# Gated cross-attention and ternary feed-forward block: input loads cut and ordered by tile, and engine orders to match

## What was changed

The input tiles are listed in `LOADS`, one string to a load, and laid out in DRAM and on the chip in that order, with a semaphore for each load. x of a batch is loaded with c of an earlier batch and t of one earlier still. The load of batches 6 and 7 is split; w1 follows the load with x7, and w2 stands ahead of the load with c7 and t7. The waits name the tile that the instruction reads. The order of instructions on GpSimd, ScalarE, VectorE and TensorE is changed, and with it the ring of PSUM banks. The instructions themselves, but for the loads, stay the same.

```diff
+
+LOADS = ["x0", "x1", "c0", "c1 x2", "t0 x3", "t1 c2 x4", "t2 c3 x5", "t3 c4 x6", "t4 c5 x7", "t5 c6 t6", "c7 t7"]
...
-    RING = "M0 T0 M1 U0 T1 U1 U2 U3 U4 U5 U6 U7 T2 U8 U9 T3 U10 U11 U12 U13 U14 U15".split()
+    RING = "M0 T0 U0 M1 T1 U1 U2 U3 U4 U5 U6 U7 T2 U8 U9 T3 U10 U11 U12 U13 U14 U15".split()
...
+        tiles = " ".join(LOADS).split()
+        col_of = {name: HDR + i * N for i, name in enumerate(tiles)}
+        load_of = {name: i for i, names in enumerate(LOADS) for name in names.split()}
...
-        def batch_wait(engine, b):
-
-            engine.wait_ge(b_in[min(b - 2, 4)], 16)
+        def wait_for(engine, name):
+
+            engine.wait_ge(acts_in[load_of[name]], 16)
...
-            def load(c0, c1, done):
-                sp.dma_start(a_sb[:, c0:c1], acts[:, c0:c1]).then_inc(done, 16)
-
-            load(HDR, HDR + N, x_in[0])
-            load(HDR + N, HDR + 2 * N, x_in[1])
-            load(HDR + 2 * N, HDR + 3 * N, c_in[0])
-            load(HDR + 3 * N, HDR + 6 * N, c_in[1])
-            load(HDR + 6 * N, HDR + 9 * N, b_in[0])
-            load(HDR + 9 * N, HDR + 12 * N, b_in[1])
-            load(HDR + 12 * N, HDR + 15 * N, b_in[2])
-            load(HDR + 15 * N, HDR + 18 * N, b_in[3])
+            def load(i):
+                names = LOADS[i].split()
+                cols = slice(col_of[names[0]], col_of[names[-1]] + N)
+                sp.dma_start(a_sb[:, cols], acts[:, cols]).then_inc(acts_in[i], 16)
+
+            load(0)
+            load(1)
+            load(2)
+            load(3)
+            load(4)
+            load(5)
+            load(6)
+            load(7)
+            load(8)
             sp.dma_start(w1_sb[:, 0:HALF], w1[:, 0:HALF]).then_inc(w1_in[0], 16)
             sp.dma_start(w1_sb[:, HALF:WCOLS], w1[:, HALF:WCOLS]).then_inc(w1_in[1], 16)
-            load(HDR + 18 * N, HDR + 24 * N, b_in[4])
+            load(9)
             sp.dma_start(w2_sb[:, :], w2).then_inc(w2_in, 16)
+            load(10)
...
-            gate_half()
             rstd_x(0, 1)
             rstd_x(1, 2)
+            gate_half()
             rstd_x(2, 3)
             q_of(2)
             rstd_x(3, 4)
             q_of(3)
             rstd_x(4, 6)
             q_of(4)
+            q_of(5)
             rstd_x1(0)
-            q_of(5)
             z_of(0)
             z_of(1)
             rstd_x(6, 8)
             q_of(6)
-            q_of(7)
             rstd_x1(1)
             z_of(2)
             z_of(3)
+            q_of(7)
+            gated_bias()
             mask(1, 0)
             mask(1, 1)
             rstd_x1(2)
-            gated_bias()
             z_of(4)
             z_of(5)
             x1b_of(0)
-            x1b_of(1)
+            gate_negative()
             rstd_x1(3)
             z_of(6)
             z_of(7)
-            gate_negative()
+            x1b_of(1)
...
-                if b < 2:
-                    act_e.wait_ge(c_in[1], 16)
-                else:
-                    batch_wait(act_e, b)
+                wait_for(act_e, f"t{b}")
...
             scale_cT(0)
             tanh(0)
             scale_cT(1)
+            scale_cT(2)
             tanh(1)
-            scale_cT(2)
+            tanh(2)
             scale_cT(3)
-            tanh(2)
             scale_cT(4)
+            tanh(3)
+            abs_sum(0, 0)
+            abs_sum(0, 1)
             scale_cT(5)
-            abs_sum(0, 0)
-            tanh(3)
-            abs_sum(0, 1)
             tanh(4)
+            tanh(5)
+            z_hi(0)
             abs_sum(1, 0)
-            tanh(5)
             abs_sum(1, 1)
-            z_hi(0)
+            scale_cT(6)
             tanh(6)
-            scale_cT(6)
-            tanh(7)
             scale_cT(7)
+            z_hi(1)
             gelu(0)
-            z_hi(1)
             gelu(1)
             gelu(2)
+            tanh(7)
...
-                    dve.wait_ge(x_in[b], 16)
-                else:
-                    batch_wait(dve, b)
...
             stats_x(0)
             stats_x(1)
             q_of(0)
+            stats_x(2)
             q_of(1)
-            stats_x(2)
             stats_x(3)
             stats_x(4)
+            stats_x(5)
             residual1(0)
-            stats_x(5)
+            stats_x(6)
             stats_x1(0)
             residual1(1)
             stats_x1(1)
+            stats_x(7)
             residual1(2)
             stats_x1(2)
-            stats_x(6)
-            stats_x(7)
             residual1(3)
+            stats_x1(3)
             threshold(0)
-            stats_x1(3)
             mask(0, 0)
-            mask(0, 1)
             ternary(0, 0)
             z_lo(0)
+            mask(0, 1)
+            ternary(0, 1)
+            threshold(1)
             residual1(4)
-            threshold(1)
-            ternary(0, 1)
+            residual1(5)
             stats_x1(4)
-            residual1(5)
+            z_lo(1)
             act_rest(0)
-            z_lo(1)
             stats_x1(5)
+            residual1(6)
             act_rest(1)
+            act_rest(2)
             ternary(1, 0)
-            act_rest(2)
             act_rest(3)
             ternary(1, 1)
-            residual1(6)
+            residual1(7)
             act_rest(4)
-            residual1(7)
             stats_x1(6)
             stats_x1(7)
...
+            residual2(1)
             act_rest(10)
-            residual2(1)
+            act_rest(11)
             residual2(2)
-            act_rest(11)
             act_rest(12)
+            act_rest(13)
             residual2(3)
-            act_rest(13)
             act_rest(14)
+            act_rest(15)
             residual2(4)
-            act_rest(15)
...
+                wait_for(pe, f"c{b}")
+                if b >= 2:
...
@@ -621,27 +616,27 @@
             pv(0)
             scores(2)
             pv(1)
+            scores(3)
             pv(2)
-            scores(3)
+            pv(3)
             scores(4)
-            pv(3)
             mean(0)
             scores(5)
+            transposes(0)
             pv(4)
-            transposes(0)
             pv(5)
             scores(6)
+            up(0)
             mean(1)
-            scores(7)
-            up(0)
             transposes(1)
             up(1)
+            scores(7)
             up(2)
             pv(6)
             up(3)
-            pv(7)
             up(4)
             up(5)
+            pv(7)
             up(6)
             up(7)
...
+            down(3)
             up(14)
             up(15)
-            down(3)
...
-    ctxT = ctx.transpose(0, 2, 1).reshape(B, N // P, P, D).transpose(2, 0, 1, 3).reshape(P, B, N)
-    cols = [head, x[0], x[1]]
-    for b in range(2):
-        cols += [ctx[b], ctxT[:, b]]
-    for b in range(2, B):
-        cols += [x[b], ctx[b], ctxT[:, b]]
+    ctxT = ctx.transpose(0, 2, 1).reshape(B, N // P, P, D).transpose(0, 2, 1, 3).reshape(B, P, N)
+    source = {"x": x, "c": ctx, "t": ctxT}
+    cols = [head] + [source[name[0]][int(name[1])] for name in " ".join(LOADS).split()]
```

More of the change, by code:

```diff
@@ L65, in flamingo_gated_block @@
         gates = a_sb[:, 0:2]
-        x_at = [HDR, HDR + N] + [HDR + 3 * b * N for b in range(2, B)]
-        c_at = [HDR + 2 * N, HDR + 4 * N] + [HDR + (3 * b + 1) * N for b in range(2, B)]
+        tiles = " ".join(LOADS).split()
+        col_of = {name: HDR + i * N for i, name in enumerate(tiles)}
+        load_of = {name: i for i, names in enumerate(LOADS) for name in names.split()}
         def x_of(b):
-            return a_sb[:, x_at[b]:x_at[b] + N]
+            return a_sb[:, col_of[f"x{b}"]:col_of[f"x{b}"] + N]
         def c_of(b):
-            return a_sb[:, c_at[b]:c_at[b] + N]
+            return a_sb[:, col_of[f"c{b}"]:col_of[f"c{b}"] + N]
         def cT_of(b):
-            return a_sb[:, c_at[b] + N:c_at[b] + 2 * N]
+            return a_sb[:, col_of[f"t{b}"]:col_of[f"t{b}"] + N]
         def b1_of(j):
@@ L135, in flamingo_gated_block @@
         head_in = sem("head_in")
-        x_in = [sem(f"x_in{b}") for b in range(2)]
-        c_in = [sem(f"c_in{b}") for b in range(2)]
-        b_in = [sem(f"b_in{i}") for i in range(5)]
+        acts_in = [sem(f"acts_in{i}") for i in range(len(LOADS))]
         w1_in = [sem("w1_in0"), sem("w1_in1")]
@@ L398, in stats_x @@
             def stats_x(b):
-                if b < 2:
-                    dve.wait_ge(x_in[b], 16)
-                else:
-                    batch_wait(dve, b)
+                wait_for(dve, f"x{b}")
                 nc.vector.bn_stats(stats1[:, b, :], x_of(b)).then_inc(stats1_done, 1)
```

## The computation

```python
def reference(x, ctx, g_xattn, g_ffn, w1, b1, w2, b2):
    q = layernorm(x)                                   # over the 256 columns, eps 1e-5
    s = sigmoid(einsum('bdn,bdm->bnm', q, ctx) / sqrt(128))
    x = x + tanh(g_xattn) * einsum('bvn,bnm->bvm', ctx, s)
    z = layernorm(x)
    w1q, w2q = ternary(w1), ternary(w2)                # clip(round(w / mean|w|), -1, 1)
    h = gelu(einsum('bsd,fd->bsf', z, w1q) + b1)       # f = 1024
    return x + tanh(g_ffn) * (einsum('bsf,df->bsd', h, w2q) + b2)
```

## The kernel as it stood

| what | value |
|---|---|
| time, median of 3 runs (lowest to highest) | 62.48 us (62.22 to 64.01) |
| the profiled execution: its time, its span | 62.04 us, 60.1 us |
| granted TensorE clock | 1.00 of full speed |
| TensorE (PE) matmul busy | 52.7 us, 88% |
| VectorE (DVE) / ScalarE (ACT) / GpSimd (POOL) busy | 37.2 / 39.3 / 36.0 us |
| TensorE busy in 5.30 to 22.30 us | 14.38 of 17.00 us |
| TensorE busy in 22.30 to 33.50 us | 10.32 of 11.20 us |
| TensorE busy in 33.50 to 47.90 us | 14.40 of 14.40 us |

### One profiled run, no edit

The page is one execution under the profiler, slowest core; times in us unless marked ns, Lnnn a source line. Parts: engine busy times, 40 slices in busy tenths (PEclk is TensorE's granted clock), DMA queues, the critical chain, the costliest instruction groups (busy, mean ns, idle before and its releaser), DMA issues.

```text
span 60.1 us, 1089 instructions
## 1 busy us (share of the span) xinstructions
PE 52.7 (88%) x349; PEld 45.9 (76%) x349; DVE 37.2 (62%) x81; ACT 39.3 (65%) x94; POOL 36.0 (60%) x64
## 2 busy tenths in 40 slices
PE   2999986999980996899999899999999999999920
PEld 0434745776850885899999799999999999999910
DVE  1074357891999399697979995738476408840330
ACT  2610791889319969989999929499989999200000
POOL 6047068889789989999998998999900000000000
PEclk9999999999999999999999999999999999999999
DMA  0879999999920000000000000002003100222012
GB/s 0 192 174 372 366 394 321 360 443 433 429 98 0 0 0 5 5 0 11 0 0 5 0 0 0 0 0 87 11 0 125 49 0 0 87 87 87 33 55 87
DMA packets 3029, 6.49 MB, mean 108 GB/s; under 512 B 464, under 2 KB 1872, under 8 KB 2896
## 3 DMA queue, kind: packets, MB, share of 16 engines
q1 hardware_dynamic: 2880, 6.42, 29.9%
q10 hardware_dynamic: 144, 0.01, 0.2%
HBM read 5.38 MB, written 1.05 MB: 107 GB/s over the span
## 4 chain that ended last, share of the span: by engine, by line
PE 40%; POOL 22%; DMA 16%; SPq 8%; DVE 6%; issue 4%; POOLq 0%; DVEq 0%
PE bank L612 26%; DMA a_sb<-in_acts 16%; PE bank L592 13%; POOL large L250 12%; SPq L171 6%; POOL q_sb L215 5%; POOL z_sb L244 3%; DVE w2q L446 2%; PE bank L579 1%; DVE stats L403 1%; DVE out_sb L465 1%; SPq L181 1%; SPq L182 1%; DVE x L415 1%; DVE mv L405 1%
## 5 line engine op out<-in xcount | busy, mean ns | idle before, releaser
L592 PE MATMUL bank<-zT_hi,w1q 128*128 128x256 f32 x64 | 16.1, 292 | 0.0
L612 PE MATMUL bank<-w2q,act_hi 128*128 128x256 f32 x64 | 15.7, 285 | 0.2 <-DVE x L415 0.2
L612 PE MATMUL bank<-w2q,act_lo 128*128 128x256 f32 x64 | 15.5, 283 | 0.0
L592 PE MATMUL bank<-zT_lo,w1q 128*128 128x256 f32 x64 | 15.4, 280 | 0.0
L341 ACT ACTIVATE act_hi<-bank,a_sb 128x256 fp32r<-128x256 f32 x32 | 13.9, 508 | 1.4 <-PE bank L592 1.2
L344 ACT ACTIVATE bank<-bank,a_sb 128x256 f32<-128x256 f32 x32 | 13.7, 494 | 0.0
L458 DVE TENSOR_TENSOR act_lo<-bank,act_hi 128x512 fp32r<-128x512 f32 x16 | 10.8, 684 | 4.3 <-ACT bank L344 4.1
L612 PEld LDWEIGHTS bank<-w2q,act_hi 128*128 128x128 f32 x64 | 12.1, 189 | 0.4 <-issue 0.4
L612 PEld LDWEIGHTS bank<-w2q,act_lo 128*128 128x128 f32 x64 | 12.1, 190 | 0.0
L592 PEld LDWEIGHTS bank<-zT_hi,w1q 128*128 128x128 f32 x64 | 12.1, 188 | 0.1
L592 PEld LDWEIGHTS bank<-zT_lo,w1q 128*128 128x128 f32 x64 | 12.1, 188 | 0.1
(11 more groups left out here) (42 smaller groups left out, 59.5 us busy)
## 6 DMA issues: line engine op xcount, KB each, us to landing
a_sb<-in_acts SPq DMA_DIRECT2D x5, 384.0 KB, 5.3
w_sb<-in_w SPq DMA_DIRECT2D x1, 1152.0 KB, 11.4
w_sb<-in_w SPq DMA_DIRECT2D x2, 512.0 KB, 7.6
out_x<-out_sb SPq DMA_DIRECT2D x8, 128.0 KB, 1.7
a_sb<-in_acts SPq DMA_DIRECT2D x1, 768.0 KB, 9.4
a_sb<-in_acts SPq DMA_DIRECT2D x3, 128.0 KB, 2.5
a_sb<-in_acts ACTq DMA_DIRECT2D x1, 8.0 KB, 2.7
```

What stands on the lines that cost most here:

```text
L592: mm = nc.tensor.matmul(bank_of(f"U{u}")[:, i * n:(i + 1) * n], w1q[:, j, c, :], part[:, c, a * D:e * D], start=(c == 0 and k == 0), stop= ...
L612: mm = nc.tensor.matmul(o_ps[b % 2][:, 0:N], part[:, first_unit[g] + u, col:col + D], w2q[:, j, :], start=(j == 0 and k == 0), stop=(j == ...
```

## Timing with the edit

The edit saved 1.5% of the run time.

| kernel | median us | kernel before beside it, us | ratio, 95% interval |
|---|---|---|---|
| changed, first measurement | 61.41 | 62.28 | 0.9845 (0.981 to 0.988) |
| changed, second measurement | 61.63 | 62.41 | 0.9888 (0.982 to 0.9956) |

A forecast was written before the change was run, and what follows sets the result against it. The prediction took TensorE to set the end, its first down projection held by GpSimd's masks of w2. That chain moves 1.3 plus some 0.4 less about 0.5 us; 62.48 less 1.4 gives 61.1 us, range 59.8 to 62.7.

The forecast's parts named there:

- the gaps of TensorE: TensorE's three large gaps, together 3.25 us; those at q of batch 2 (0.85) and tanh of batch 5 (1.75) should go.
- x2 lands near 5.85 us: x2, now in the fifth tile, was to come near 5.85 us and shrink GpSimd's 2.16 us wait by about 1.3 us.
- x6 and x7 give some 0.4 us: GpSimd's chain to the masks of w2 was to move some 0.4 us from x6 and x7 arriving with earlier loads.
- two things give part back early: Against the first gap's gain: x2 statistics ahead of q of batch 1, about 0.5 us; t0 one tile later, about 0.1 us.
- The other, t0: t0 was to move from fifth to sixth tile, with the tanh of batch 0 behind it, giving back about 0.1 us.
- the prediction's own price: Landing time per tile of the loads, about 0.33 us, from the sixth tile at 6.19 and x2 at 7.17.
- TensorE cannot keep the gaps: First down projection needs w2's masks on GpSimd, then 1.28 us on VectorE; it starts only about 1.2 to 1.5 us earlier.
- the third gap: TensorE's 0.65 us wait for z before the second transposes; no gain expected, perhaps a larger gap.
- The sum: Kernel time as 62.48 less 1.4, which is 61.1 us; chain terms 1.3 from x2, some 0.4, less about 0.5.
- the other side: In-order queues meet late tiles, q of batches 6 and 7 stays slow, masks a microsecond later: 63.8 us; slower by over 2%, 0.13.
- the likeliest case: Whole kernel faster by over 2%, chance 0.50, against 0.37 within 2% and 0.13 slower by over 2%.

## Afterwards

### Why the prediction was right in its time and wrong in its path

The main cause of the gain: the kernel before ended a fixed time after the load that held x6 and x7. The first down projection started 18.40, 18.39 and 18.38 us after VectorE began to read x6, in three traces where it did so at different times (15.09 to 15.50 us): two of the kernel before and one of it with x2 moved earlier. w2 landed at a fixed distance too there, 15.61 to 15.65 us ahead of the first down projection; that x6 and not w2 held it shows in two traces with x6 early, where that distance is 14.63 us. VectorE's statistics of x6 release GpSimd's q of batches 6 and 7, its z and its masks of w2. The new loads bring x6 and x7 ahead of w1, which takes this chain off the path; a second one, from the landing of w2 through the tanh of batch 5, is about 1 us shorter and was in the way next. The chain also became shorter than the earlier landing makes it. With the new loads and one ScalarE instruction moved, VectorE read x6 1.24 us earlier (13.85 against 15.09), but GpSimd was through with z of batch 3 2.56 us earlier (21.62 against 24.18): its q of batches 6 and 7 had met VectorE's masks and ternary values of w1 and took 3.14 us, and now took 1.09 us, mostly ahead of them. With the new loads, that one instruction moved and all other orders as before, the kernel took 61.57 us beside 62.07 (ratio 0.9833, 0.9714 to 0.9951), about as much as the whole change (0.9845 and 0.9888). Opening one of the two chains alone won little: x6 and x7 early, with w2 landing at 19.12 us, took 62.11 beside 62.25; the tanh of batch 5 ahead of the sums over w2 took 62.21 beside 62.41.

Point by point:

- That the gaps of TensorE ahead of q of batch 2 (0.85 us) and at the tanh of batch 5 (1.75 us) go: right, both went. Two new ones came, of 0.92 and 1.14 us.
- That x2 lands near 5.85 us and shortens GpSimd's wait by 1.3 us: right. VectorE read x2 at 5.84, and the wait fell from 2.16 to 0.83 us. But the prediction took this as the main term of the sum, and x2 alone, moved ahead by 0.1 to 0.7 us with nothing else changed, gave 62.59 us beside 62.25: GpSimd caught up behind x2, only to wait for the statistics of x6, 0.63 us there against 0.43 and 0.32 in two traces of the kernel before.
- That x6 and x7 give some 0.4 us: 0.4 us is what GpSimd visibly waited for them (0.43 us), but they were the true head of the chain, so their term was too small. A short wait says how much later that input was than the engine's other work, not how much hangs on it.
- That two things give part back early: right for the statistics of x2 ahead of q of batch 1. The first two scores took 2.94 us against 2.46, 0.48 us for the estimated 0.5. The other, t0, was misread: by its loads it goes from the sixth tile to the seventh, at the prediction's own price 0.33 us and not 0.1, and ScalarE read it at 6.49 us against 6.19 (6.74 in a second trace of the kernel before, so one trace of each does not size it). Not seen was that the scaling of t2 ahead of the tanh of batch 1 adds a wait of its own, 0.92 us in the trace.
- That TensorE cannot keep the gaps because the masks of w2 hold the first down projection, so that it starts 1.2 to 1.5 us earlier: this is the step that failed. The masks did begin 1.1 us earlier, at 23.07 against 24.18, and the last ternary half was done at 32.53; the down projection started at 33.27 against 33.49. TensorE was late, not w2. The change had moved the first of the up projection's 16 units one place ahead in the ring of banks, so that the third unit waits until VectorE has taken `act_lo` of the first out of its bank, and had put that first unit's gelu behind ScalarE's copy of the second transposes, which wait for GpSimd's z. With the gelu put back ahead of that copy on ScalarE, and `act_lo` ahead of the copy's rest on VectorE, the wait of 1.14 us was gone and the kernel took 60.63 us beside 61.63.
- That the third gap, at the second transposes, gives no gain: right. It even grew from 0.65 to 1.07 us: the transposes still waited for GpSimd's z of batch 3, and the scores of batch 7 had been moved behind them.
- The sum: its terms, 1.3 + 0.4 - 0.5, make 1.2 us; 1.4 us were forecast and 0.8 to 0.9 us measured. (The 63.8 us of the other side is not worked out either: masks a microsecond later make 63.5.) The term that the sum did not have is the wait for the bank: with it put right the gain was 62.41 - 60.63 = 1.8 us. The predicted time of 61.1 us is near 61.41 and 61.63 in part by luck: a mechanism left out took back what was won at places that the sum had priced otherwise. The range, 59.8 to 62.7 us, held the unchanged time as well, and the likeliest case, 0.50 for over 2% faster, did not come.

Open: why the gaps of the two traces come to the same 3.5 us while the medians differ by 0.8 us is answered only in part. The first trace of before is of an execution of 62.04 us, below the medians of 62.28 and 62.41; its second, at 62.44 us, has the first down projection at 33.89, 0.62 us behind the changed kernel's 33.27. The gain of 0.2 to 0.4 us of moving only the sums over w2 is not explained by the two chains. Whether x6 and x7 alone carry the gain when w2 lands on time was not measured: the kernel that won it changed all loads. Why w2 landed about 1 us later with x6 and x7 in a load of their own was not separated: there are more loads and packets in it, and a second trace of the kernel before shows landings that differ by 0.4 us with no change at all.

### What to carry to other kernels

Look for the landing that the end follows by a fixed lag: compare two executions of the same kernel whose loads land at different times, and see which later event moves by exactly as much. Where two loads move together, as here, change the order of one to tell them apart. Earlier loads pay only up to the next such landing, so check the second one before sizing the gain. When loads are reordered, walk each in-order engine for an instruction that now reads a late tile ahead of work that is ready (with one such instruction in its old place four runs here took 63.38 to 65.29 us, with it moved 60.76 to 61.83), and when a ring of buffers is reordered, write down for each user whose release it now waits for.

### What the runs showed of the hardware

GpSimd is slowed while VectorE makes the ternary weights. In the changed kernel one q on GpSimd took 0.56 us when VectorE did other work, and 1.60 us where it met the ternary instruction (timelines of GpSimd and VectorE):

```profile
9.44 0.56 POOL L218 TENSOR_SCALAR q_sb<-a_sb,neg_mean,rstd 128x256 f32<-128x256 f32 x1
...
17.23 1.60 POOL L218 TENSOR_SCALAR q_sb<-a_sb,neg_mean,rstd 128x256 f32<-128x256 f32 x1
...
17.19 1.28 DVE L443 SCALAR_TENSOR_TENSOR w1q<-w_sb,nthr,large 128x1024 fp32r<-128x1024 f32 x1
```

The ternary instruction started 0.04 us ahead of q and ended at 18.47; q ended at 18.83. The Trainium skill, page "SBUF — State Buffer", section "Who interferes with whom", says that a VectorE instruction with two inputs in SBUF contends with a GpSimd instruction that reads SBUF. The trace agrees: both conditions hold here, and q lasted 1.04 us longer. This slow q stands in the changed kernel's chain.

The granted clock fell after TensorE's wait of 3.38 us in the kernel with the new loads and the old engine orders. From 17.3 to 22.3 us it was 0.66 on average, that is partly at 1.2 and partly at 2.4 GHz, and the scores of one batch took 2.05 us instead of 1.02. This adds to that kernel's loss. In the kernel before, behind a wait of 1.75 us, the granted clock stayed at 1.00. The length of one wait does not settle it: with x2 moved earlier the clock stayed at 1.00 behind a wait of 2.12 us, and with the sums over w2 moved, in a run of 62.97 us, it fell behind one of 2.00 us, to 0.50 from 23 to 25 us.
